# Fewer, wider one-hot blocks that start ahead of the first attention unit, with the later tiles' statistics on ScalarE

### What does this kernel compute?

```python
x = x + tanh(g_xattn) * xattn(layernorm(x), ctx)
x = x + tanh(g_ffn) * ffn(layernorm(x))

def xattn(x, cond):
    q = (x @ Wq + bq) * hd**-0.5          # 16 heads of 16
    k, v = cond @ Wkv + bkv
    q, k = fq_sym(q, per row and head), fq_sym(k, per row and head)
    v = fq_sym(v, per channel over all keys)
    attn = fq_unsigned(softmax(q @ k.T))  # rounded to 255 levels
    return (attn @ v) @ Wp + bp

def ffn(x):                               # 256 -> 688 -> 256
    h = silu(x @ lut[gate_idx].T) * (x @ lut[up_idx].T)
    return h @ lut[down_idx].T
```

### What was edited?

The decoding uses 9 blocks of one-hots in place of 16: three of 14, 14 and 15 groups for each of the gate and up weights and three of two chunks for the down weights. An instruction covers up to 2048 columns. The whole first block is made ahead of unit 0, and the pieces after it run three units ahead of where they stood. The third score buffer joins at unit 34 in place of 38, and loads of spread indices change in size and place. The mean and variance of tiles 1 to 7 come from two passes of ScalarE with accumulation, with a step of GpSimd behind each; their Newton steps come after `bp` and `wp` are scaled. v is rounded on GpSimd, and the repeated low part of keys 2 and 3 is copied there. The first query projection inside the loop moves from unit 2 to unit 4.

```diff
     PG = 5
-    MG = 2 * PG
-    MARKS = [(m, a * P, min(MG, GS - a) * P) for m in range(2) for a in range(0, GS, MG)] + \
-            [(2, f * DG * P, DG * (P if f < FCH - 1 else FR)) for f in range(FCH)]
+    BG = ((0, 14), (14, 28), (28, GS))
+    BF = ((0, 2), (2, 4), (4, FCH))
+    rows_of = lambda f: P if f < FCH - 1 else FR
+    MARKS = [(m, a * P, (b - a) * P) for m in range(2) for a, b in BG] + \
+            [(2, a * DG * P, DG * sum(rows_of(f) for f in range(a, b))) for a, b in BF]
...
-    CHUNKS = ((0, MG * P, 3 * MG * P, IC), (0, 2 * MG * P, IC), (0, FCH // 2 * DG * P, IC))
-    SPREADS = {3: (1, 0), 7: (1, 1), 12: (2, 0), 18: (2, 1)}
-    PIECE_AT = {1 + i: i for i in range(NP)}
-    UNIT_OF = {i: u for u, i in PIECE_AT.items()}
+    CHUNKS = ((0, 14 * P, 28 * P, IC), (0, 28 * P, IC), (0, 4 * DG * P, IC))
+    SPREADS = {3: (1, 0), 6: (1, 1), 10: (2, 0), 16: (2, 1)}
+    of_block = lambda b: [q for q in range(NP) if PIECES[q][4] == b]
+    AHEAD = len(of_block(0))
+    PIECE_AT = {1 + i - AHEAD: i for i in range(AHEAD, NP)}
+    UNIT_OF = {**{i: 0 for i in range(AHEAD)}, **{i: u for u, i in PIECE_AT.items()}}
+    def entries_with(i):
+        block = of_block(PIECES[i][4])
+        k = block.index(i)
+        return range(-(-k * VP // len(block)), -(-(k + 1) * VP // len(block)))
...
-    TRIPLE = max(DECODE_AT) // 2 * 2 + 6
+    TRIPLE = max(DECODE_AT) // 2 * 2 + 4
...
-        X_UNITS = {1: 1, 6: 2, 10: 3, 14: 4}
+        X_UNITS = {3: 1, 7: 2, 11: 3, 14: 4}
...
-            return 2 if n == 1 else (n - 2) * H + 12
+            return 4 if n == 1 else (n - 2) * H + 12
...  (GpSimd)
+            def means():
+                pool.wait_ge(s["sums_ready"], NT - 1)
+                pool.tensor_scalar(mean1[:, 1:NT], sums1[:, 1:NT], -1.0 / C, 0.0, ALU.mult, ALU.add).then_inc(s["mean_ready"], 1)
+            def variances():
+                pool.wait_ge(s["squares_ready"], NT - 1)
+                pool.tensor_scalar(var1[:, 1:NT], squares1[:, 1:NT], 1.0 / C, EPS, ALU.mult, ALU.add).then_inc(s["var_given"], 1)
...
             def integers_of_v(m):
+                pool.wait_ge(s["v_step"], 4)
+                pool.tensor_scalar(vT[:, m, :], vT[:, m, :], vinv[:, m:m + 1], ROUND, ALU.mult, ALU.add).then_inc(s["vrounded"], 1)
...
+            repeat_lower_part(2)
             quantise_q(0, 2)
-            invert_std(1, 1, NT)
+            repeat_lower_part(3)
+            quantise_q(0, 3)
+            means()
             for m in V_ORDER:
                 integers_of_v(m)
+            variances()
...
                 pool.tensor_scalar(wp_sb[:, k, :], wp_sb[:, k, :], vscale[:, k:k + 1], UNIT, ALU.mult, ALU.mult).then_inc(s["wp_scaled"], 1)
+            invert_std(1, 1, NT)
             clear_weights()
...  (ScalarE)
+            act.wait_ge(s["in_x"], 16)
+            for t in range(1, NT):
+                nc.scalar.activation(xn[:, t, :], x_sb[:, t, :], ACT.Identity, accum_out=sums1[:, t:t + 1]).then_inc(s["sums_ready"], 1)
+            act.wait_ge(s["consts"], 5)
+            nc.scalar.copy(identh[:, :], ident[:, :]).then_inc(s["identh_ready"], 1)
+            act.wait_ge(s["mean_ready"], 1)
+            for t in range(1, NT):
+                nc.scalar.activation(xn[:, t, :], x_sb[:, t, :], ACT.Square, bias=mean1[:, t:t + 1],
+                                     accum_out=squares1[:, t:t + 1]).then_inc(s["squares_ready"], 1)
...
-                if u + 1 in X_UNITS and u:
+                if u + 1 in X_UNITS:
+                    act.wait_ge(s["shift_ready"], 2)
                     norm_x(range(*x_group(X_UNITS[u + 1])))
...
-            act.wait_ge(s["shift_ready"], 2)
-            norm_x(range(*x_group(1)))
...  (VectorE)
+            def guess(a, b, n):
+                chain(nc.vector.tensor_scalar(bits1[:, a:b], var1[:, a:b].bitcast(i32), 1, None, ALU.logical_shift_right), "stats_step", n)
                 nc.vector.tensor_scalar(rstd1[:, a:b].bitcast(i32), bits1[:, a:b], -1.0, float(0x5F3759DF), ALU.mult,
                                         ALU.add).then_inc(s["var_ready"], 1)
...
+                if u == 1:
+                    dve.wait_ge(s["var_given"], 1)
+                    guess(1, NT, 6)
                 if u in PIECE_AT:
-                    block = PIECES[PIECE_AT[u]][4]
-                    of_block = [q for q in range(NP) if PIECES[q][4] == block]
-                    n = VP // len(of_block)
-                    mark_places(block, range(of_block.index(PIECE_AT[u]) * n, (of_block.index(PIECE_AT[u]) + 1) * n))
+                    mark_places(PIECES[PIECE_AT[u]][4], entries_with(PIECE_AT[u]))
...
-            dve.wait_ge(s["in_x"], 16)
-            guess_rstd(1, 4, 1, NT)
             largest_v(0)
             largest_v(1)
-            round_v()
+            scale_v()
...
+            dve.wait_ge(s["kq_ready"], KB)
+            mark_places(0, range(VP))
             for u in range(NU):
                 max_unit(u)
                 beside(u)
...  (TensorE, ahead of the first product with v)
+                    pe.wait_ge(s["qz_ready"], 2)
```

More of the change, by code:

```diff
@@ L70, in gated_cross_attention_and_lut_ffn @@
     JG = DG // 2
-    PIECES = [(m, a, min(PG, GS - a), P, m * -(-GS // MG) + a // MG, a % MG * P) for m in range(2) for a in range(0, GS, PG)] + \
-             [(2, (f, j), JG, rows, 2 * -(-GS // MG) + f, j * rows) for f in range(FCH) for rows in (P if f < FCH - 1 else FR,)
-              for j in range(0, DG, JG)]
+    PIECES = [(m, g, min(PG, b - g), P, m * len(BG) + k, (g - a) * P)
+              for m in range(2) for k, (a, b) in enumerate(BG) for g in range(a, b, PG)] + \
+             [(2, (f, j), JG, rows_of(f), 2 * len(BG) + k, (f - a) * DG * P + j * rows_of(f))
+              for k, (a, b) in enumerate(BF) for f in range(a, b) for j in range(0, DG, JG)]
     NP = len(PIECES)
-    CHUNKS = ((0, MG * P, 3 * MG * P, IC), (0, 2 * MG * P, IC), (0, FCH // 2 * DG * P, IC))
-    SPREADS = {3: (1, 0), 7: (1, 1), 12: (2, 0), 18: (2, 1)}
-    PIECE_AT = {1 + i: i for i in range(NP)}
-    UNIT_OF = {i: u for u, i in PIECE_AT.items()}
+    CHUNKS = ((0, 14 * P, 28 * P, IC), (0, 28 * P, IC), (0, 4 * DG * P, IC))
[8 more added lines that the diff above has]
+        return range(-(-k * VP // len(block)), -(-(k + 1) * VP // len(block)))
     DECODE_AT = {}
     for piece in range(NP):
-        ready = max(UNIT_OF[q] for q in range(NP) if PIECES[q][4] == PIECES[piece][4]) + 1
+        ready = max(UNIT_OF[q] for q in of_block(PIECES[piece][4])) + 1
         DECODE_AT[max([ready] + [u + 1 for u in DECODE_AT])] = piece
@@ L127, in gated_cross_attention_and_lut_ffn @@
         xn = sb("xn", [P, NT, C], fp32)
-        stats1 = sb("stats1", [P, NT, 6], fp32)
-        mv1 = sb("mv1", [P, NT, 2], fp32)
+        stats1 = sb("stats1", [P, 1, 6], fp32)
+        mv1 = sb("mv1", [P, 1, 2], fp32)
+        sums1 = sb("sums1", [P, NT], fp32)
+        squares1 = sb("squares1", [P, NT], fp32)
+        mean1 = sb("mean1", [P, NT], fp32)
         var1 = sb("var1", [P, NT], fp32)
@@ L147, in gated_cross_attention_and_lut_ffn @@
         idx_sb = [w[:, :, :].rearrange("p a n -> p (a n)").bitcast(i32)[:, 0:IW] for w in (wg, wu, wd)]
-        idx16 = sb("idx16", [P, MATS, IW], bf16)
+        idx16 = sb("idx16", [P, 2, IW], bf16)
         marks = sb("marks", [P, HOTS, VP, MARK_W], bf16)
@@ L218, in gated_cross_attention_and_lut_ffn @@
             consts identh_ready wp_scaled gates_ready bp_scaled xbias_ready
-            stats_step var_ready rstd_step rstd_ready shift_ready xn_ready xnT_ready xnT_stored
+            sums_ready mean_ready squares_ready var_given stats_step var_ready rstd_step rstd_ready shift_ready xn_ready xnT_ready xnT_stored
             kproj_ready k_step kint_ready kq_ready khi_ready klo_ready kparts_ready kT_landed
@@ L286, in buffer_before @@
             return u - 2 if u < TRIPLE else u - 3
+        L = [score_buffer(u) for u in (NU - 2, NU - 1, NU - 3)]
         DEEP = TRIPLE // 2
@@ L304, in yT_bank @@
         def yT_bank(p):
-            return S[2][:, 2 * GU_W:2 * GU_W + C] if p == NT - 2 else AT
+            return L[2][:, 2 * GU_W:2 * GU_W + C] if p == NT - 2 else AT
         def turned_bank(u, b):
@@ L311, in turned_bank @@
             first = 0 if i and b < BLK // 2 else 2 * GU_W
-            return S[i][:, first:first + 2 * GU_W].bitcast(u16)
+            return L[i][:, first:first + 2 * GU_W].bitcast(u16)
         def ffn_bank(p, g):
@@ L319, in ffn_bank @@
                 return AT.rearrange("p (a n) -> p a n", a=2)
-            return S[min(g, 2)][:, first:first + 2 * (b - a) * P].rearrange("p (a n) -> p a n", a=2)
+            return L[min(g, 2)][:, first:first + 2 * (b - a) * P].rearrange("p (a n) -> p a n", a=2)
         def last_group(c):
@@ L325, in down_bank @@
         def down_bank(p):
-            return S[0][:, 0:C] if p == NT - 2 else B[:, 0:C]
+            return L[0][:, 0:C] if p == NT - 2 else B[:, 0:C]
         def decode_bank(i):
@@ L355, in transpose_keys @@
```

(55 more changed lines are left out.)

### Where does the old version spend its time?

The page is one execution under the profiler, slowest core; times in us unless marked ns, Lnnn a source line. Parts: engine busy times, 40 slices in busy tenths (PEclk is TensorE's granted clock), DMA queues, the critical chain, the costliest instruction groups (busy, mean ns, idle before and its releaser), DMA issues. The chain is left out here.

```text
span 285.7 us, 7178 instructions
## 1 busy us (share of the span) xinstructions
PE 240.5 (84%) x2662; PEld 172.3 (60%) x2662; DVE 245.3 (86%) x510; ACT 206.9 (72%) x388; POOL 152.8 (54%) x287
## 2 busy tenths in 40 slices
PE   6998129756965969888999999999999999979996
PEld 6753016544754656556567558667656656758975
DVE  3798998996999999979899899899899989995513
ACT  0544067865865677789989979989997999995333
POOL 1568281792378544697385376457448534444430
PEclk9999555997898689999999999999999999999999
DMA  7659999997979956689999999999999999996001
GB/s 255 206 178 223 233 287 236 243 196 132 203 131 166 217 97 128 122 154 148 262 174 184 244 196 253 189 210 191 178 250 193 232 189 188 229 162 149 18 3 37
DMA packets 164502, 52.04 MB, mean 182 GB/s; under 512 B 159346, under 2 KB 162548, under 8 KB 164468
## 3 DMA queue, kind: packets, MB, share of 16 engines
q1 hardware_dynamic: 161888, 49.49, 87.8%
q10 hardware_dynamic: 2580, 2.10, 2.2%
HBM read 9.63 MB, written 2.11 MB: 41 GB/s over the span
## 5 line engine op out<-in xcount | busy, mean ns | idle before, releaser
L858 DVE TENSOR_SCALAR_CACHE_REDUCE ctxT_sb<-S 128x1024 f16<-128x1024 f32 x128 | 152.5, 1218 | 11.0 <-PE S L1070 10.4
L673 ACT ACTIVATE work<-S,ebias 128x1024 uint16<-128x1024 f32 x80 | 88.7, 1111 | 26.6 <-DVE ctxT_sb L858 26.2
L1070 PE MATMUL S<-keysT,qT 64*128 64x512 f16 x256 | 52.4, 409 | 31.2 <-ACT work L673 21.3
L673 ACT ACTIVATE spread<-S,ebias 128x1024 uint16<-128x1024 f32 x48 | 53.1, 1111 | 3.0 <-DVE ctxT_sb L858 2.9
L1070 PEld LDWEIGHTS S<-keysT,qT 64*128 64x128 f16 x256 | 12.2, 93 | 51.6 <-ACT work L673 28.7
L847 DVE TENSOR_SCALAR marks<-spread,group_sb 128x1280 bf16<-128x1280 bf16 (+2 forms) x64 | 36.5, 614 | 2.4 <-PE S L1177 2.3
L547 POOL TENSOR_TENSOR vT<-vT 128x256 f32<-128x256 f32 x21 | 15.3, 728 | 41.6 <-ACT vT L708 41.6
L1177 PE MATMUL S<-pickers,marks 128*128 128x96 bf16 (+1 forms) x536 | 33.1, 225 | 0.5
L1177 PEld LDWEIGHTS S<-pickers,marks 128*128 128x128 bf16 (+1 forms) x536 | 29.1, 109 | 3.6 <-issue 2.7
L523 POOL TENSOR_TENSOR parts<-parts 128x160 f32<-128x160 f32 (+3 forms) x30 | 14.6, 488 | 29.3 <-ACT parts L682 29.3
L1140 PE MATMUL B<-yT,wg 128*128 128x128 f32 x144 | 25.2, 297 | 1.7 <-ACT yT L695 0.9
(11 more groups left out here) (172 smaller groups left out, 436.0 us busy)
## 6 DMA issues: line engine op xcount, KB each, us to landing
spread<-idx_dram SPq DMA_DIRECT2D x2, 640.0 KB, 6.2
idx_dram<-idx SPq DMA_DIRECT2D x3, 344.0 KB, 5.5
ctxT_sb<-ctxT SPq DMA_DIRECT2D x2, 512.0 KB, 4.0
out<-x_sb SPq DMA_DIRECT2D x8, 128.0 KB, 2.1
x_sb<-x ACTq DMA_DIRECT2D x1, 896.0 KB, 13.1
spread<-idx_dram SPq DMA_DIRECT2D x1, 768.0 KB, 4.8
spread<-idx_dram SPq DMA_DIRECT2D x1, 736.0 KB, 6.4
wg<-idx SPq DMA_DIRECT2D x1, 688.0 KB, 7.1
```

The source lines that it names most:

```text
L673: nc.scalar.activation(probs[pair_buffer(p)][:, j, :], score_buffer(u)[:, :], ACT.Exp, bias=ebias[u % 3][:, :], scale=-1.0, accum_out=psum ...
L858: nc.vector.tensor_scalar(junk[:, u % 2, :], score_buffer(u)[:, :], math.log(PMAX), None, ALU.add, ALU.min, accum_out=ebias[u % 3][:, :]). ...
L1070: last = nc.tensor.matmul(score_buffer(u)[:, c * HALF:(c + 1) * HALF], qT[t % 2][c * R:(c + 1) * R, h, :], keysT[c * R:(c + 1) * R, h, :], ...
```

### What were the times without the change?

| | |
|---|---|
| time, median of 3 | 287.28 us (287.13 to 289.78) |
| profiled execution | 287.43 us, span 285.7 us |
| busy in the span | matmuls 240.5 us, weight loads 172.3, VectorE 245.3, ScalarE 206.9, GpSimd 152.8 |
| row maxima, L858 | 128 on VectorE, mean 1.22 us |
| one-hots, L847 | 64 instructions on VectorE, 36.5 us, from 39.8 to about 116 us |
| v's rounding on VectorE, L836 | 1.42 us from 36.09 |
| seven tiles' statistics on VectorE, L762 and L765 | 2.38 and 0.56 us from 29.95 |
| their Newton steps and shift on GpSimd | 33.49 to 38.15 us |
| ScalarE idle ahead of its first normalisation at 38.18 | 9.75 us |

### Did it help?

New time over old: 0.974, so faster.

The changed kernel takes 280.79 us (280.28 to 281.52, 4 runs) against 288.03 us for the kernel before in the same runs: a ratio of 0.974 (0.970 to 0.977). The prediction was 281.5 us.

A forecast was written before the change was run, and what follows sets the result against it. VectorE was taken to set the pace from unit 4 to unit 30. Of 12 us gained there 3 were out of reach; 9 less 2.5 for the late start, less 0.5 for index waits, gave about 6: 281.5 us, range 277.5 to 286.

The forecast's parts named there:

- the engine that sets the pace: Units 4 to 30: VectorE bounds the kernel, busy 10.00 us of 10 between 100 and 110 us; matmuls 7.75, ScalarE 7.61.
- the 28 instructions fewer: One-hots on VectorE: the same columns in 36 instructions instead of 64, up to 13.7 us, taken as 9 us gained.
- The price of an instruction: VectorE's one-hots: 0.49 us for each instruction as such, from a line through 538 ns (384 columns) and 656 ns (1280).
- The block ahead of unit 0: Four one-hot instructions, some 0.7 us each, run ahead of the first unit, taking another 3 us from the loop.
- the matmuls and score buffers: In the loop: they would limit units near 2 us each, putting 3 us of VectorE's gain out of reach.
- the 12 us: Gain on VectorE in the loop, before 3 us of it are taken as out of reach.
- The late start: Unit 4 starts about 2.5 us later: reciprocal roots come only near 46 us, and ScalarE's normalisation at unit 2 waits.
- The 14 passes: ScalarE before its first exponential: passes over 256 columns, some 10 us with sum reads, from 28.4 to about 39.4 us.
- The waits on the indices: One-hots' indices, now needed three units earlier: waits cost 0.5 us of the gain.

### Why the prediction came out right, and which of its steps did not

**The main cause is the number of one-hot instructions on VectorE.** The prediction named VectorE as the engine that sets the pace from unit 4 to unit 30 and the 28 instructions fewer as the largest gain. Both hold. The kernel before with its one-hots in 9 wide blocks, and of the rest only what these force, took 280.80 us, 0.974 of the kernel before (0.969 to 0.979); the whole change took 280.79 us, 0.974 as well. The changed kernel with every one-hot cut in two took 287.45 us, 0.994. The one-hots took 36.5 us before, 30.8 in the changed kernel, 29.8 with the wide blocks alone and 41.0 when cut.

**The price of an instruction was mis-sized.** The prediction drew a line through two means, 538 ns for 384 columns and 656 ns for 1280, read 0.49 us per instruction from it, and took 9 us for 28 instructions. The time that VectorE was busy with one-hots fell by 5.7 us, or 0.20 us each, and not all of that is the instruction's own. A mean mixes that with waiting, and a duration overlaps the next instruction's by 0.08 us. The pace is read from undisturbed one-hots, from start to the next start. Two pairs in the kernel before (1280 and 384 columns), each with the maximum that follows, and one of 2048 columns with the wide blocks alone:

```profile
69.11 1.01 DVE L847 TENSOR_SCALAR marks<-spread,group_sb 128x1280 bf16<-128x1280 bf16 x2
70.03 1.22 DVE L858 TENSOR_SCALAR_CACHE_REDUCE ctxT_sb<-S 128x1024 f16<-128x1024 f32 x1
...
113.61 0.55 DVE L847 TENSOR_SCALAR marks<-spread,group_sb 128x384 bf16<-128x384 bf16 x2
114.08 1.22 DVE L858 TENSOR_SCALAR_CACHE_REDUCE ctxT_sb<-S 128x1024 f16<-128x1024 f32 x1
```

```profile
95.85 0.74 DVE L853 TENSOR_SCALAR marks<-spread,group_sb 128x2048 bf16<-128x2048 bf16 x1
96.51 1.21 DVE L864 TENSOR_SCALAR_CACHE_REDUCE ctxT_sb<-S 128x1024 f16<-128x1024 f32 x1
```

That is 0.235 us for 384 columns and 0.66 for 2048, so 0.26 ns a column and 0.14 us per instruction, and the 1280 columns in between fit (0.46 us each). The 28 instructions fewer are 3.8 us by this price. The other 1.9 us are waiting: against the undisturbed duration of each width (0.31 us at 384 columns, 0.55 at 1280, 0.74 at 2048), the one-hots lasted 8.5 us longer in all before and 6.6 us in the changed kernel. The 384-column instructions had carried much of the waiting (mean 538 ns, the shortest 302), so the prediction's line was too flat and its price per instruction too high.

The Trainium skill, "VectorE: DVE Perf Modes", section "The TRN2 errata", says that VectorE's operations from SBUF carry a fixed cost for each instruction, with a measured fixed term of about 150 cycles, and 693 ns for a copy of 2048 bf16 columns. At the page's 0.96 GHz these cycles are 0.16 us, an estimate. The records agree in kind and nearly in size: 0.14 us each by the line above, and 0.74 us for the undisturbed 2048-column one-hot.

**The block ahead of unit 0 was counted as 3 us and is worth less.** It did take work out of the loop: of the 8.3 us that the one-hots lost between units 4 and 30, 2.6 are work now done earlier. With the 9 blocks kept and nothing made ahead, the kernel took 282.67 us, 0.979 against 0.974, or about 1.6 us, and the intervals meet. As far as these intervals resolve, that only repays what the other moves cost, since the wide blocks alone, with nothing ahead and the statistics where they had been, reach the whole gain.

**That the matmuls and score buffers would hold back about 3 us was wrong.** Between units 4 and 30 VectorE's work fell by 8.2 us and its idle time grew by 0.9 us, and not for scores: the maxima waited 0.7 us for them there, against 1.7 before. The kernel stayed bound by VectorE, with a gain on it smaller than the 12 us from which those 3 were taken.

**The late start was right in its outline, wrong in what waited for what, and too large at the named unit.** The prediction had the reciprocal roots near 46 us and ScalarE's normalisation in unit 2 waiting for them. The roots and their shift were there at 45.85, but ScalarE didn't wait: it had worked without a pause since 44.65 and came to the normalisation at 46.20. It was TensorE that waited for the normalised tiles, 1.04 us; its decoding matmuls came behind them from 47.87, and VectorE stood 1.40 us before the one-hots at 49.49 that needed a block decoded. Unit 4 started 0.2 us late rather than 2.5, and unit 5 2.3 us late. The 14 passes cost less than the 10 us assumed (and the prediction's own ends, 28.4 and 39.4, are 11 apart): they ran from 28.62 to about 35.4 us, and the first exponential then waited for its maximum until 38.90.

**Moving the statistics and v's rounding off VectorE gained nothing that was measured.** With them back on VectorE the first maximum started 4.7 us later (42.33 against 37.63), and the kernel took 280.68 us, 0.973 (0.969 to 0.978).

**The waits on the indices were real and larger than the 0.5 us counted.** VectorE waited 2.8 us for them, 1.4 before each of two one-hots. Waits on a decoding went from 2.3 us in the kernel before, where the block at unit 10 needed one of that same unit, to the 1.4 us ahead of 49.49.

The misses cancel, and that the time came out 0.7 us from the forecast is in part luck: 9 + 3 - 3 - 2.5 - 0.5 = 6 was forecast, and 8.2 - 0.9 - 0.2 = 7.1 us is what the changed kernel is ahead by at unit 30. The 7.2 us at the last unit and the 7.3 us in the span are that same lead, carried to the end.

### What carries over to other kernels?

Where VectorE is busy 10 us of 10 and works in pieces, count the instructions before counting the bytes: here 28 fewer over the same columns were worth about 7 us, some 5 of them at like clock, and the room for wider buffers came from giving the cast indices two slots in place of three. Take the price of an instruction from undisturbed ones of two widths, from one start to the next, not from means, which hold waits. Each instruction fewer can also be a wait fewer: here the own price made 3.8 us and the waits 1.9. And try the widening alone before adding moves that make room for it: here everything else could have been left out at no cost in time.

### What did the runs show that was not expected?

One-hots of one width differ by up to a factor of two. In the changed kernel's timeline two of 2048 columns, and what GpSimd did:

```profile
81.83 0.79 DVE L882 TENSOR_SCALAR marks<-spread,group_sb 128x2048 bf16<-128x2048 bf16 x1
...
85.51 1.04 POOL L532 TENSOR_SCALAR qparts<-qq 128x1024 f16<-128x1024 f32 x1
...
85.62 1.48 DVE L882 TENSOR_SCALAR marks<-spread,group_sb 128x2048 bf16<-128x2048 bf16 x1
```

The long one starts 0.1 us behind a GpSimd instruction of 1.04 us and takes 0.7 us more than the other. The Trainium skill, "SBUF — State Buffer", section "SBUF: two separate sides", has VectorE's two-port modes and GpSimd share a port pair that the first to start holds for its whole instruction. This row fits that: the GpSimd instruction ends at 86.55, and the one-hot 0.55 us later, which is 0.2 us less than it takes undisturbed.

All the long ones look like this. Take an undisturbed one-hot as 0.21 us and 0.26 ns a column, as at 384, 1280 and 2048 columns. Of the 208 one-hots in the traces of the kernel before, the changed one, the wide blocks alone and the cut, 111 lasted over 60 ns longer, and each of the 111 ended 0.2 us less than its undisturbed duration, within 30 ns, after the end of a GpSimd instruction that ran when it started or began within 0.1 us. What they lasted longer adds up to 8.5 us before, 6.6 changed, 5.4 with the wide blocks alone and 12.0 with the cut. No run here took GpSimd's work away, so what the kernel would gain by that is not shown.

The cut cost more than the instructions' own price. 36 more at 0.14 us are 4.9 us, and the one-hots grew by 10.2 us; the other 5.4 us are this waiting, with GpSimd's program as it was. So the count of instructions also sets how much VectorE waits behind GpSimd.

The mean granted TensorE clock goes with the time. The profiled executions had 0.934 before, 0.945 changed, 0.945 with the wide blocks alone and 0.922 with the cut ones. Among executions at 0.939 or 0.940 the kernel before took 285.49 and 286.29 us, the cut one 283.88 and 285.96, the changed one 280.46 and 281.52, the one with the wide blocks alone 279.51 and 282.25. At like clock the gain is therefore about 5 us, and some 2 us of the medians' 7 come with a clock that is low more often in the slower kernels. Whether a slower pace lowers the clock or the reverse stays open.
